# A two-layer decoder on one core: a new order of TensorE's work in the context attention and the self attentions

**Trace summary.** One profiled execution on the slowest core, in us unless ns is written; L12 is line 12 of the kernel. 1 busy time (PEld: TensorE's weight loads), 2 busy tenths in 40 slices (PEclk: granted clock), 3 DMA queues, 4 the chain that ended last, 5 costly groups with the idle time before them and its releaser, 6 DMA issues. The chain is left out here.

```text
span 1556.2 us, 44739 instructions
## 1 busy us (share of the span) xinstructions
PE 1289.0 (83%) x17559; PEld 917.6 (59%) x17559; DVE 1018.9 (65%) x2390; ACT 820.5 (53%) x1334; POOL 511.9 (33%) x544
## 2 busy tenths in 40 slices
PE   5986299999999999999998759997896897763695
PEld 2775036666666666666666537775775465442695
DVE  3554278888888888888887256665554454336796
ACT  1443218777777777777776552223443375543122
POOL 3221666666566666665660030001211000003000
PEclk9876559999999999999999859998996799885798
DMA  4000333232333333233220020004600399933300
GB/s 113 2 0 15 106 127 104 98 110 94 97 110 110 110 110 106 94 106 106 87 88 32 2 81 1 1 0 152 173 0 16 98 284 254 261 108 136 84 2 25
DMA packets 57880, 140.12 MB, mean 90 GB/s; under 512 B 21104, under 2 KB 30688, under 8 KB 56832
## 3 DMA queue, kind: packets, MB, share of 16 engines
q1 hardware_dynamic: 57728, 137.88, 29.5%
HBM read 92.65 MB, written 0.95 MB: 60 GB/s over the span
## 5 line engine op out<-in xcount | busy, mean ns | idle before, releaser
L917 DVE TENSOR_REDUCE c_thirds<-c_ring 112x1 f32<-112x500 f32 x768 | 481.3, 671 | 91.6 <-PE c_ring L791 88.5
L1011 ACT ACTIVATE c_P<-c_psE 125x896 f32<-125x896 f32 x384 | 350.9, 919 | 120.2 <-PE c_psE L834 118.1
L791 PE MATMUL c_ring<-c_Kst,c_Qst 64*112 64x500 f16 x768 | 172.8, 395 | 17.9 <-DVE c_thirds L917 12.5
L834 PE MATMUL c_psE<-c_Qst,c_Kst 64*125 64x112 f16 x3072 | 168.6, 229 | 17.6 <-ACT c_P L1011 9.7
L738 POOL TENSOR_TENSOR c_k_hi<-c_keys_f,c_one 128x500 f16<-128x500 f32 x96 | 98.1, 1022 | 218.4 <-ACT c_keys_f L984 191.7
L846 PE MATMUL c_psO<-c_P,c_V 125*32 125x168 f32 x3072 | 168.7, 313 | 0.0
L834 PEld LDWEIGHTS c_psE<-c_Qst,c_Kst 64*125 64x125 f16 x3072 | 118.5, 134 | 75.3 <-ACT c_P L1011 46.9
L709 POOL TENSOR_TENSOR c_ctx_lo<-c_ctx_f,c_ctx_hi 128x500 f16<-128x500 f32 x96 | 109.1, 1137 | 7.5
L741 POOL TENSOR_TENSOR c_k_lo<-c_keys_f,c_k_hi 128x500 f16<-128x500 f32 x96 | 108.9, 1135 | 7.5
L849 PE MATMUL c_psO<-c_P,c_V 125*32 125x56 f32 x3072 | 108.5, 213 | 0.0
L849 PEld LDWEIGHTS c_psO<-c_P,c_V 125*32 125x32 f32 x3072 | 100.1, 110 | 9.9
(11 more groups left out here) (317 smaller groups left out, 2656.5 us busy)
## 6 DMA issues: line engine op xcount, KB each, us to landing
c_ctx_f<-in_ctxT SPq DMA_DIRECT2D x32, 750.0 KB
c_Kst<-c_k_hi SPq DMA_DIRECT2D x64, 375.0 KB
c_ctxT<-in_ctxT SPq DMA_DIRECT2D x32, 750.0 KB, 23.9
c_rows<-in_ctx SPq DMA_DIRECT2D x32, 672.0 KB
c_Kst<-c_k_lo SPq DMA_DIRECT2D x32, 375.0 KB
c_Qst<-c_q_hi SPq DMA_DIRECT2D x64, 56.0 KB
m_spread<-m_flat SPq DMA_DIRECT2D x8, 392.0 KB, 7.6
c_mask<-in_mask SPq DMA_DIRECT2D x32, 82.0 KB
```

What stands on the lines that cost most here:

```text
L791: nc.tensor.matmul(ring[k % Units.RING][0:PT, 0:THIRD], Qst[v][strips[half], g, 2 * half:2 * half + 2, :], Kst[v][strips[half], g, THIRD * ...
L834: mm = nc.tensor.matmul(psE[0:CHUNK, units.slot(h, unit), half, PT * g:PT * (g + 1)], Kst[u][rows, g, CHUNK * c:CHUNK * (c + 1)], Qst[u][r ...
L917: nc.vector.tensor_reduce(thirds[:, tile, third:third + 1], ring[k % Units.RING][0:PT, 0:THIRD], AX.X, ALU.max).then_inc(max_read, 1)
L1011: nc.scalar.activation(P[:, c % P_SLOTS, :, :].rearrange("p g (a n) -> p a g n", a=2), psE[0:CHUNK, units.slot(u % 2, ("exp", c)), :, 0:2 ...
```

**Old kernel.**

- device time, median of 3 runs: 1574.81 us (1554.81 to 1577.04)
- profiled execution: 1557.99 us, span 1556.2 us, mean granted clock 0.891
- TensorE (PE) busy: 1289.0 us, 83% of the span
- VectorE (DVE) busy: 1018.9 us, 65%
- ScalarE (ACT) busy: 820.5 us, 53%
- GpSimd (POOL) busy: 511.9 us, 33%

**Computes.**

```python
x = ln(x + self_attention0(x))        # causal, rotary positions
x = ln(x + context_attention(x, ctx)) # softmax over 1500 context rows, 16 heads
x = ln(x + top2_experts(x))
x = ln(x + self_attention1(x))        # bias table log(exp(-dist) + 1e-8)
x = ln(x + masked_attention(x, ctx))  # one head of width 128, mask
x = ln(x + choosing_experts(x))
```

**Modification.** In the context attention the units K and V move from a place after the even chunks, on their own, to a place after the odd chunks, directly ahead of the weighted values; shift, den and y go behind the weighted values of chunks 3, 5 and 11. VectorE adds the output y at the start of the next (odd) step instead of at the end of the even one, and takes the reciprocals of the denominators one chunk later. In the self attentions TensorE begins a step with the score products of pair t; their bias has been put into PSUM in the step before, in two halves, each when the half's scores have been read. Then come the transposes of pair t-1, with the turning of the result of pair t-2 between them, the output, the weighted values and the values of the next pair.

```diff
@@ self_attention, tensor engine, step(t, u, i)
+                if has(t, 0, PAIRS):
+                    pe.wait_ge(xs_ready, t + 1)
+                    pe.wait_ge(kbd_ready, 2 * t + 2)
+                    ... score products of the four groups, s_ready
                 if has(t, 1, PAIRS + 1):
                     for half in range(2):
                         ... transposes of P of pair t-1
-                if has(t, 2, PAIRS + 2):
-                    ... turn O of pair t-2 (now turn_result, between the halves)
-                if has(t, 0, PAIRS):
-                    wait_pos(pe, s_used, 2 * t)
-                    ... bias of all four groups, then the score products
+                        if half == 0 and has(t, 2, PAIRS + 1):
+                            turn_result(t, u)
+                if has(t, -1, PAIRS - 1):
+                    make_bias(t, 0)
                 ... output of pair t-2
                 if has(t, 1, PAIRS + 1):
-                    pe.wait_ge(t_moved, 2 * t)
-                    for b in range(2):
-                        for hp in range(H // 2):
+                    for hp in range(H // 2):
+                        if hp % 4 == 0:
+                            pe.wait_ge(t_moved, 2 * t - 1 + hp // 4)
+                        for b in range(2):
                             ... weighted values
                 if has(t, -1, PAIRS - 1):
+                    make_bias(t, 1)
                     ... values of pair t+1
+            def make_bias(t, half):
+                wait_pos(pe, s_used, 2 * t + 1 + half)
+                for g in (2 * half, 2 * half + 1):
+                    for part in range(PARTS):
+                        nc.tensor.matmul(psS[:, g, 0:GC], ident_bf16[:], ...,
+                                         start=(part == 0), stop=False, skip_group_check=True)
@@ self_attention, scalar engine, step: move_turned(0), then OT, then move_turned(1)
@@ Units
-    PLAN = {0: [("K", 0)], 2: [("K", 1)], 4: [("K", 2), ("shift", 0)], 5: [("den", 0)],
-            6: [("V", 0)], 8: [("V", 1)], 10: [("V", 2)], 11: [("y", 0)]}
+    EARLY = {1: ("K", 0), 3: ("K", 1), 5: ("K", 2), 7: ("V", 0), 9: ("V", 1), 11: ("V", 2)}
+    LATE = [{3: ("shift", 0), 5: ("den", 0), 11: ("y", 0)}, {3: ("shift", 0)}]
@@ context_attention, tensor engine, step
-                    for kind, k in Units.AFTER[u % 2][c]:
-                        if units.has(kind, s):
-                            make[kind](s, u, i, k)
+                    make_unit(s, u, i, Units.EARLY.get(c))
                     if c % TAIL == TAIL - 1:
                         ... weighted values of two chunks
+                    make_unit(s, u, i, Units.LATE[u % 2].get(c))
@@ context_attention, vector engine, step
-                    if ("y", 0) in Units.AFTER[h][c] and units.has("y", s):
-                        ... add y to x, statistics
-                    if h == 0 and units.has("den", s) and 5 <= c < 5 + HG:
-                        j = c - 5
+                    if h == 1 and c == 0 and has(s, 3, B + 1):
+                        add_output(s - 1, i)
+                    if isinstance(s, int) and s == B and c == CHUNKS - 1:
+                        add_output(s, i)
+                    if h == 0 and units.has("den", s) and 6 <= c < 6 + HG:
+                        j = c - 6
```

More of the change, by code:

```diff
@@ L352, in step @@
                 v = 1 - u
+                if has(t, 0, PAIRS):
+                    pe.wait_ge(xs_ready, t + 1)
+                    pe.wait_ge(kbd_ready, 2 * t + 2)
+                    for g in range(GROUPS):
+                        strip = slice(32 * g, 32 * g + 32)
+                        for b in range(2):
+                            mm = nc.tensor.matmul(psS[QP * b:QP * (b + 1), g, 0:GC], q_pair[strip, u, b, :],
+                                                  Kbd[strip, u, b, :], start=False, stop=True, skip_group_check=True)
+                        if g % 2 == 1:
+                            mm.then_inc(s_ready, 1)
                 if has(t, 1, PAIRS + 1):
@@ L362, in step @@
                         mm.then_inc(t_ready, 1)
-                if has(t, 2, PAIRS + 2):
[L364 to L367, removed]
-                if has(t, 0, PAIRS):
-                    pe.wait_ge(xs_ready, t + 1)
-                    pe.wait_ge(kbd_ready, 2 * t + 2)
-                    wait_pos(pe, s_used, 2 * t)
[L372 to L378, removed]
-                        for b in range(2):
[L380 to L383, removed]
+                        if half == 0 and has(t, 2, PAIRS + 1):
+                            turn_result(t, u)
+                if isinstance(t, int) and t == PAIRS + 1:
+                    turn_result(t, u)
+                if has(t, -1, PAIRS - 1):
+                    make_bias(t, 0)
                 if has(t, 2, PAIRS + 2):
@@ L406, in step, with turn_result @@
                     mm.then_inc(v_ready, 1)
+            def turn_result(t, u):
+                pe.wait_ge(o_moved, t - 1)
+                pe.wait_ge(vbd_ready, min(t + 1, PAIRS) if isinstance(t, int) else t + 1)
+                wait_pos(pe, ot_moved, t - 2)
+                nc.tensor.transpose(psOT[:, 0:128], O[:, u, :], core.ident[:]).then_inc(ot_ready, 1)
+            def make_bias(t, half):
+                wait_pos(pe, s_used, 2 * t + 1 + half)
+                for g in (2 * half, 2 * half + 1):
+                    for part in range(PARTS):
+                        nc.tensor.matmul(psS[:, g, 0:GC], ident_bf16[:],
+                                         bias_parts[:, part, :].unsqueeze(1).to_broadcast([128, HG, S]),
+                                         start=(part == 0), stop=False, skip_group_check=True)
             in_steps(pe, *steps, step)
@@ L483, in step, with move_turned @@
                 v = 1 - u
-                if has(t, 1, PAIRS + 1):
[L485 to L489, removed]
+                def move_turned(half):
+                    act.wait_ge(t_ready, 2 * t - 1 + half)
+                    wait_pos(act, o_ready, t - 1)
+                    nc.scalar.copy(PTr[:, 4 * half:4 * half + 4, :],
+                                   psT[0:PT, half, :].rearrange("p (h c) -> p h c", c=128)).then_inc(t_moved, 1)
+                if has(t, 1, PAIRS + 1):
+                    move_turned(0)
                 if has(t, 2, PAIRS + 2):
@@ L498, in step @@
                         nc.scalar.copy(dst, src).then_inc(ot_moved, 1)
+                if has(t, 1, PAIRS + 1):
+                    move_turned(1)
                 if has(t, -1, PAIRS - 1):
@@ L526 @@
     PER_STEP = {"exp": CHUNKS, "V": 3, "K": 3, "shift": 1, "den": 1, "y": 1}
-    PLAN = {0: [("K", 0)], 2: [("K", 1)], 4: [("K", 2), ("shift", 0)], 5: [("den", 0)],
-            6: [("V", 0)], 8: [("V", 1)], 10: [("V", 2)], 11: [("y", 0)]}
-    AFTER = [[[unit for unit in plan.get(c, []) if h == 0 or unit[0] not in ("den", "y")] for c in range(CHUNKS)]
-             for h, plan in enumerate((PLAN, PLAN))]
+    EARLY = {1: ("K", 0), 3: ("K", 1), 5: ("K", 2), 7: ("V", 0), 9: ("V", 1), 11: ("V", 2)}
+    LATE = [{3: ("shift", 0), 5: ("den", 0), 11: ("y", 0)}, {3: ("shift", 0)}]
+    AFTER = [[[plan[c] for plan in plans if c in plan] for c in range(CHUNKS)]
+             for plans in ((EARLY, LATE[0]), (EARLY, LATE[1]))]
     ORDER = [[unit for c in range(CHUNKS) for unit in [("exp", c)] + after[c]] for after in AFTER]
@@ L854, in _, with make_unit @@
             make = {"V": values, "K": keys, "shift": shift, "den": denominators, "y": output}
+            def make_unit(s, u, i, unit):
+                if unit is not None and units.has(unit[0], s):
+                    make[unit[0]](s, u, i, unit[1])
             def step(s, u, i):
@@ L897, in queries, with add_output @@
                                                        ALU.subtract).then_inc(q_lo_made, 1)
+            def add_output(s, i):
+                units.wait_ready(dve, s, i, ("y", 0))
+                nc.vector.tensor_tensor(x[:, i - 1, :], psE[0:PT, units.slot(0, ("y", 0)), 0, 0:128],
+                                        x[:, i - 1, :], ALU.add).then_inc(read["y"], 1)
+                if has(s, 4, B + 1):
+                    dve.wait_ge(read["y"], i - 1)
+                    nc.vector.bn_stats(core.stats[:, i - 2, :], x[:, i - 2, :])
             def step(s, u, i):
```

**Forecast.** TensorE's program order was taken to bound both places; 18 us from the context attention, 16 us from the self attentions and 5 us for the clock, together 39 us of 1574.81, gave 1536 us, between 1502 and 1572.

**Effect.** Slower: a run takes 1.9% more time than it did.

The changed kernel takes 1602.53 us (median of 4 runs, 1588.93 to 1606.41) where the kernel before takes 1572.06 us (median of 4 runs): the ratio is 1.019, with a 95% interval of 1.011 to 1.028. It is slower, clear of no change; whether by more than 2% the interval leaves open. The profiled execution has a span of 1602.9 us (before: 1556.2 us).

What follows compares the result with a forecast made beforehand.

Steps and rivals of the forecast that it cites:

- the credit for the slots: Context attention: next scores ready sooner, psE slot asked for later; a fifth of 2.8 us, 0.55 us a step, 18 us.
- The rival: Context attention: burst leaves VectorE 0.5 us more idle a step, eating the self attentions' gain; about 1570 us; within 2% 0.35.
- The self attentions: Self attentions: scores first breaks the ring of waits, some 0.3 us stays; 0.5 us a step, 16 us over 32 steps.
- The granted clock: Self attentions: the granted clock rises a little from 0.91, credited with 5 us.

**Why the prediction was wrong.**

The forecast was a gain of 2.5%, half from the context attention and half from the self attentions. The kernel became 1.9% slower.

**The main cause.** The loss is the context attention's: its step, one for each sequence, went from 20.55 to 23.57 us, and the stage became 90 us longer. The larger part of it, 1.98 of the 3.02 us a step and 51 of the 90 us, comes from the new place of the units K and V. They used to stand between the two score chunks of a pair, each of which brings two products for the maxima; now two score chunks and four products follow one another, and unit and weighted values come behind. With that placement alone undone the step was 21.59 us and the kernel took 1537.0 us (one run). How it costs: VectorE needs about 0.63 us for each product and has a ring of three banks, so the fourth product holds TensorE up (0.63 us in one such pair), and then VectorE gets nothing during a unit and two weighted values. TensorE's wait for VectorE before these products rose from 36.0 to 117.3 us, VectorE's idle time for them from 88.5 to 210.8 us. With reductions of half the length that wait fell by 45.8 us and 31 steps by 44 us in all, so VectorE's pace there is on the path; that a deeper ring would have removed the loss isn't shown, as none was tried. The ring isn't alone: with the odd chunk's products moved apart the wait for it fell to 37.2 us, but the units then waited for the exponents of the first score chunk, which hold one of the two slots of PSUM that scores and units share, and a step took 27.73 us (about 27 us where the granted clock was 1.00; four of the steps had it at 0.50 for 24 to 38 us). With K and V behind the weighted values the scores waited for the units, and the step was 23.64 us. The ring of three, the two slots and TensorE's fixed order took turns as the one that held the step up; of the places tried, only the one between the two scores did well by all of them.

**The step that failed: the credit for the slots.** The prediction took the scores' wait for the exponents (1.3 us a step) and the wait for the ring (1.5 us) together and credited a fifth, 0.55 us a step, as gain. (The 1.5 us count 20 steps; the 538 products of that row are 22.4 steps of 24, which makes it 1.3 us, and the credit over 32 steps 17 us in place of 18.) The first wait did go, from 46.9 us to 4.7 us in the whole run. But it gave nothing back: the wait for the ring rose by 81.3 us, and the step lost 3.02 us. With K and V put back the scores' wait was there again, 58.5 us, and the step was 1.98 us shorter all the same. So the wait that the prediction set out to remove was not what a step's length hung on.

**The rival was right, its size was not.** The burst of four products against a ring of three was named as the way to the other side, with 0.5 us more idle time of VectorE in each step. It was (210.8 - 88.5) / 32 = 3.8 us. The mean share of VectorE, 85%, says nothing of when its work comes. It has 1.26 us of work for each two products; fed evenly it idled about 0.2 us between them, and fed in bursts it idled 1 us ahead of the first and held TensorE up at the fourth.

**What was not seen: the output and the shift.** The prediction gave no price to the output being added in the next step. The scores of its second chunk want the slot that holds the output, and VectorE read it only behind two reductions: 25.9 us of wait. With the addition moved ahead of these reductions that wait was 2.5 us and the kernel took 1586.5 us; about half of the wait came back, 13 us over 31 steps. What is left with K and V undone, 1.05 us a step, belongs to output, shift and denominators together; the share of shift and denominators wasn't tried by itself.

**The self attentions were undersized.** Credited were 21 us, measured 33 us in the first and 25 us in the second. With their change alone the kernel took 1508.9 us, 4.0% less than before. The mechanism was as forecast: the scores no longer stand behind the transposes of the pair before, and 0.3 to 0.5 us of wait for VectorE stay before the bias, where 0.3 us were forecast. One term was too small and one was missing. The granted clock rose to 1.00 after the first steps, from 0.91 in the second layer and 0.70 to 0.91 in the first, and 5 us had been given to it. And the swap of the two loops of the weighted values, part of the diff, had not been priced at all: the same 32 matmul instructions at full granted clock took

```profile
1132.43 1.83 PE L394 MATMUL s_psO<-s_Vbd,s_PTr 112*64 112x18 f32 x32
```

before, and after

```profile
1172.48 1.11 PE L390 MATMUL s_psO<-s_Vbd,s_PTr 112*64 112x18 f32 x32
```

which is 0.72 us a step, 23 us over 32 steps. All steps with a granted clock of 1.00 there have these lengths, 30 of 32 before and 31 of 32 after. That this comes from the loops and not from the stretch around them is read from the two traces; no run put the loops back. What the 58 us hold beyond these 23 us, 35 us, goes to the order of the scores and to the clock together, which no run separates.

**What to carry to other kernels.**

Count what each partner engine is given between two visits of the bottleneck engine, not only how much in all: in this kernel, with a ring of three and two slots, work for VectorE that came evenly was worth more than the one wait removed. Before moving a unit, write down which buffer each neighbour in the order holds and who must read it; here the wait went to the next instruction that found its buffer taken. And where a change joins two edits to stages that run one after the other, look at each stage by itself: here 58 us of gain and 90 us of loss made 2%.

**What the runs showed of the hardware.**

Alternating the half of the output partitions went with small products 1.6 times as fast: 32 matmul instructions with 64 columns of weights and 18 columns of data took 1.83 us with 16 on one half of the partitions and then 16 on the other, and 1.11 us with the halves taken in turn by the program, at a granted clock of 1.00 in both. The Trainium skill, "TensorE: Matmul & The Clock Gate", in its part "Packing small matmuls — row/col tiling", says that matmuls placed on different tiles of the array, the column tile being given by the partition where the output starts, run at the same time; these two rows agree. No run changed the order alone.

Short gaps in TensorE's work went with a lower clock. In the self attention of the second layer of the kernel before, the matmuls stood still 0.69 us ahead of the values in each step, and the granted clock of such a stretch was 0.91; in one of two neighbouring steps it was 0.50 (of the two levels, 1.2 and 2.4 GHz, the lower) while eight transposes ran, which took 1.91 us and not 1.08. In the kernel after, the longest gap between matmuls from 1160 to 1220 us is 0.28 us (0.65 us between weight loads), and the clock was 1.00 there. That the gaps made the difference is not shown; no run changed them alone.
